# Head of a linear-attention and mixture-of-experts kernel: one sequence's chain first, statistics moved, store landings counted three chunks behind

**Profile.** The page is one execution under the profiler, slowest core; times in us unless marked ns, Lnnn a source line. Parts: engine busy times, 40 slices in busy tenths (PEclk is TensorE's granted clock), DMA queues, the critical chain, the costliest instruction groups (busy, mean ns, idle before and its releaser), DMA issues.

```text
span 356.9 us, 7138 instructions
## 1 busy us (share of the span) xinstructions
PE 285.4 (80%) x2187; PEld 255.5 (72%) x2187; DVE 256.5 (72%) x992; ACT 189.5 (53%) x453; POOL 209.6 (59%) x229
## 2 busy tenths in 40 slices
PE   1967889797979797988769999999999999980000
PEld 1846668786868686865439999999999999970000
DVE  6759858968898888687786777776776776755112
ACT  3562345738383838333417777777777777750000
POOL 4000047547777777777777776777777737756400
PEclk9999989989999999899999999999999999996555
DMA  6789999604141414140251222323323473158788
GB/s 181 236 326 410 351 272 283 203 27 151 61 137 50 133 47 131 36 122 23 82 142 29 66 54 58 105 90 106 105 84 88 140 270 94 45 213 264 270 293 242
DMA packets 56166, 53.70 MB, mean 150 GB/s; under 512 B 6254, under 2 KB 50600, under 8 KB 55104
## 3 DMA queue, kind: packets, MB, share of 16 engines
q1 hardware_dynamic: 35648, 34.21, 29.9%
q0 software_dynamic: 8704, 11.07, 9.8%
q10 hardware_dynamic: 11776, 7.96, 8.0%
HBM read 23.31 MB, written 34.12 MB: 161 GB/s over the span
## 4 chain that ended last, share of the span: by engine, by line
PE 39%; DVE 17%; DMA 17%; issue 12%; POOL 10%; ACT 3%; SPq 1%; POOLq 1%; DVEq 0%; ACTq 0%
DMA shares<-yo,row_tokens 13%; POOL shares L528 10%; PE bank L777 8%; PE bank L615 4%; PE bank L570 3%; PE bank L596 3%; PE bank L633 3%; PE bank L577 3%; DVE top_idx L1179 2%; DMA pair_late<-shares 2%; PE bank L554 2%; PE bank L605 2%; PE bank L679 2%; PE bank L563 2%; PE bank L623 1%
## 5 line engine op out<-in xcount | busy, mean ns | idle before, releaser
L508 POOL DMA_INDIRECT places<-xs,spot x128 | 125.7, 982 | 88.4 <-issue 86.2
L528 POOL DMA_INDIRECT shares<-yo,row_tokens x80 | 79.7, 997 | 37.5 <-issue 17.2
L1421 DVE SCALAR_TENSOR_TENSOR hid_lo<-bank,hid_hi 128x512 fp32r<-128x512 f32 x80 | 55.3, 691 | 20.8 <-ACT hid_hi L1002 19.6
L1002 ACT ACTIVATE hid_hi<-bank 128x512 fp32r<-128x512 f32 x80 | 47.9, 599 | 17.9 <-PE bank L777 13.1
L777 PE MATMUL bank<-rt_hi,w_hi 128*128 128x256 f32 x160 | 48.5, 303 | 0.0
L777 PE MATMUL bank<-hid_hi,w_hi 128*128 128x256 f32 x160 | 48.4, 302 | 0.0
L777 PE MATMUL bank<-hid_hi,w_lo 128*128 128x256 f32 x160 | 45.2, 282 | 0.0
L777 PE MATMUL bank<-rt_hi,w_lo 128*128 128x256 f32 x160 | 45.2, 282 | 0.0
L777 PE MATMUL bank<-hid_lo,w_hi 128*128 128x256 f32 x160 | 45.2, 282 | 0.0
L777 PE MATMUL bank<-rt_lo,w_hi 128*128 128x256 f32 x160 | 45.1, 282 | 0.0
L777 PEld LDWEIGHTS bank<-hid_lo,w_hi 128*128 128x128 f32 x160 | 30.6, 191 | 0.0
(11 more groups left out here) (170 smaller groups left out, 628.2 us busy)
## 6 DMA issues: line engine op xcount, KB each, us to landing
places<-empty SPq DMA_DIRECT2D x8, 765.0 KB, 10.1
xs<-in_L_attn_x_dram SPq DMA_DIRECT2D x8, 512.0 KB, 4.8
shares<-zeros SPq DMA_DIRECT2D x8, 512.0 KB
shares<-xs SPq DMA_DIRECT2D x8, 512.0 KB, 4.3
pair_early<-shares SPq DMA_DIRECT2D x4, 1024.0 KB, 5.1
out_dram<-xs ACTq DMA_DIRECT2D x8, 512.0 KB, 5.2
pair_late<-shares SPq DMA_DIRECT2D x4, 1024.0 KB, 6.8
rows<-places ACTq DMA_DIRECT2D x24, 153.0 KB, 2.2
```

What stands on the lines that cost most here:

```text
L508: g.indirect_dma_start(out=places, out_offset=bass.IndirectOffsetOnAxis(ap=spot[:, b.n, k, t:t + 1], axis=0), in_=xs[:, b.n, t, :], in_off ...
L528: g.indirect_dma_start(out=shares, out_offset=bass.IndirectOffsetOnAxis(ap=row_tokens[:, c % KEPT, k:k + 1], axis=0), in_=yo[:, c % KEPT, ...
L1002: f(hid_hl[0][:, v, 2 * h:2 * h + 2, :].rearrange("p i n -> p (i n)"), bank[2 + 2 * v + h][:], ACT.Relu).then_inc(h_hi_ready, 1)
L1421: v.scalar_tensor_tensor(out=lo, in0=bank[2 + 2 * w + h][:], scalar=0.0, in1=hi.bitcast(F32), op0=ALU.max, op1=ALU.subtract).then_inc(h_lo ...
```

**Old kernel.**

| | us |
|---|---|
| time before, median of 3 | 358.33 (358.32 to 358.42) |
| profiled execution, its own time | 358.6 |
| its span in the trace | 356.9 |
| TensorE busy | 285.4 (80%) |
| VectorE busy | 256.5 (72%) |
| ScalarE busy | 189.5 (53%) |
| GpSimd busy | 209.6 (59%) |

**Task.**

```python
def attn(x, w_qkv, w_out):                      # x is layernorm(x)
    q, k, v = split(x @ w_qkv.T)                # heads of 8
    q, k = elu(q) + 1.0, elu(k) + 1.0
    kv = einsum('bhsd,bhse->bhde', k, v)        # one sum over the whole sequence
    out = einsum('bhsd,bhde->bhse', q, kv) / maximum(q . k.sum(seq), 1e-6)
    return out @ w_out.T
x = x + attn(layernorm(x))

weights = softmax(layernorm(x) @ W_router.T + b_router)      # 8192 x 8
top-2 of each token; for each expert the first 1280 tokens that chose it
hmid = relu(einsum('ceh,ehi->cei', inputs_tokens, experts_inter))   # 128 -> 512
out  = einsum('cei,eih->ceh', hmid, experts_out) * inputs_weights   # 512 -> 128
x = x + scatter_add(out)
```

**Modification.** In the head every engine finishes sequence 0's chain before it works on sequence 1 (orders of TensorE, ScalarE and VectorE below). The layernorm statistics of sequences 3, 4 and 5 leave the head; each of the steps t = 2 to 5 takes some. In sequence 0 VectorE normalises five tiles instead of four, and the second half of `o` uses two banks of its own. The clock-keeping matmuls of the head are fewer. The blank stores are issued ahead of the loads of x 3 to 7. GpSimd counts landings three chunks behind its issues instead of one.

```diff
-HEAD_WARM = (14, 8)
+HEAD_WARM = (8, 4)
+    BEHIND = 3
+        def o_banks(s, c):
+            return [b_k, b_q] if own_banks(s, c) else o_bank
 # SyncE
-            with sp.Fori(1, NB // 2) as i:
-                for u in range(2):
-                    load_x(Seq(i * 2 + u, u, i))
+            load_x(Seq.fixed(2))
             sp.wait_ge(empty_set, 2)
             for e in range(E):
                 sp.dma_start(blank_v[e], ...)
+            for n in range(3, NB):
+                load_x(Seq.fixed(n))
 # GpSimd, after the two indirect DMAs of chunk c
-                if c > 0:
-                    settled(c - 1)
-            settled(CHUNKS - 1)
+                if c >= BEHIND:
+                    settled(c - BEHIND)
+            for c in range(CHUNKS - BEHIND, CHUNKS):
+                settled(c)
 # TensorE, head (after make_g of sequence 0)
-                turn_x(b, 0)
-                keep_clock(6, b_o1)
                 turn_g(a)
-                turn_x(b, 1)
                 make_kv(a)
                 make_o(a, 0)
-                make_k(b, 0)
                 make_o(a, 1)
                 turn_o(a, 0)
                 make_y(a, 0)
-                make_k(b, 1)
                 turn_o(a, 1)
+                turn_x(b, 0)
                 make_y(a, 1)
                 turn_x1(a, 0)
-                make_q(b, 0)
                 turn_x1(a, 1)
                 route(a, 0)
                 route(a, 1)
+                make_k(b, 0)
+                turn_x(b, 1)
+                make_k(b, 1)
+                make_q(b, 0)
+                positions(a)
+                make_q(b, 1)
                 make_g(b, 0)
-                make_q(b, 1)
                 make_g(b, 1)
-                keep_clock(4, b_o1)
-                positions(a)
 # VectorE, head
                 phi_k(a, 0)
                 phi_k(a, 1)
+                newton(a.shift(1 - AHEAD))
+                phi_q(a, 0)
+                centre_router()
                 first_stats(2)
-                phi_q(a, 0)
+                mask_kv(a)
                 phi_q(a, 1)
-                first_stats(3)
-                mask_kv(a)
-                first_stats(4)
                 normalise_o(a, 0)
-                first_stats(5)
-                phi_k(b, 0)
                 normalise_o(a, 1)
                 residual(a, 0)
-                phi_k(b, 1)
                 residual(a, 1)
                 spread(a)
-                phi_q(b, 0)
                 newton(a)
                 choose(a)
+                weigh(a)
+                phi_k(b, 0)
+                find_places(a)
+                phi_k(b, 1)
+                phi_q(b, 0)
                 phi_q(b, 1)
-                weigh(a)
-                find_places(a)
 # VectorE, step t
                 do(normalise_o, 1, 0)
                 if t == 2:
-                    first_stats(6)
+                    first_stats(3)
+                elif t <= 5:
+                    first_stats(t + 2)
                 do(weigh, 2, first=1)
...
                 do(find_places, 2, first=1)
                 if t == 2:
-                    first_stats(7)
+                    first_stats(4)
```

More of the change, by code:

```diff
@@ L302, in k_bank, with own_banks @@
             return b_o0 if c == 1 and isinstance(s.n, int) and s.n == 0 else b_k
+        def own_banks(s, c):
+            return c == 1 and isinstance(s.n, int) and s.n == 0
+        def o_banks(s, c):
+            return [b_k, b_q] if own_banks(s, c) else o_bank
         b_t = [b_t0, b_t1]
@@ L541, in _ @@
             pe.wait_ge(const_done, 8)
+            for k in range(HEAD_WARM[0]):
+                turn(b_o1[:, 0:P], ident[:], ident[:])
             pe.wait_ge(w_in, 3 * ON_QUEUE)
-            turn(b_t0[:, 3 * P:4 * P], w_raw[:, 3, :], ident[:])
+            turn(b_g[:, 3 * P:4 * P], w_raw[:, 3, :], ident[:])
             pe.wait_ge(lift_set, 1)
@@ L546, in _ @@
             for c in range(3):
-                turn(b_t0[:, c * P:(c + 1) * P], w_up[:, c, :], ident[:])
-            turn(b_t1[:, 0:E], wr_raw[:], ident[0:E, 0:E]).then_inc(w_turned, 1)
+                turn(b_g[:, c * P:(c + 1) * P], w_up[:, c, :], ident[:])
+            turn(b_o0[:, 0:E], wr_raw[:], ident[0:E, 0:E]).then_inc(w_turned, 1)
             def turn_x(s, c):
                 pe.wait_ge(xn_ready, s.n * CH + (c + 1))
+                if isinstance(s.n, int) and s.n == 0 and c == 0:
+                    pe.wait_ge(half_normed, 1)
+                if isinstance(s.n, int) and s.n == 1:
+                    if c == 0:
+                        pe.wait_ge(ot_ready[0], 1)
+                    else:
+                        pe.wait_ge(x1t_ready[1], 1)
                 wait(pe, x1t_ready[c], s.n - 1)
@@ L561, in make_k @@
                     wait(pe, phik_ready, s.n * CH + c)
+                if isinstance(s.n, int) and s.n == 1 and c == 0:
+                    pe.wait_ge(o_ready, CH)
                 for k in range(TC):
@@ L593, in make_o @@
                 pe.wait_ge(phiq_ready, s.n * CH + (c + 1))
-                wait(pe, o_ready, s.n * CH + c)
+                if not own_banks(s, c):
+                    wait(pe, o_ready, s.n * CH + c)
                 for k in range(TC):
-                    ins = mm(o_bank[k // 2][:, (k % 2) * 256:(k % 2) * 256 + ON],
+                    ins = mm(o_banks(s, c)[k // 2][:, (k % 2) * 256:(k % 2) * 256 + ON],
                              phiqt[:, s.u, c, k * P:(k + 1) * P], kvn[:], start=True, stop=True)
@@ L601, in turn_o @@
                 pe.wait_ge(o_ready, s.n * CH + (c + 1))
-                wait(pe, xt_ready[c], s.n + 2, NB)
+                if isinstance(s.n, int) and s.n == 0:
+                    pe.wait_ge(xt_ready[c], 1)
+                else:
+                    wait(pe, xt_ready[c], s.n + 2, NB)
                 wait(pe, x1t_ready[c], s.n)
@@ L611, in make_y @@
                     wait(pe, places_read, s.n)
+                    pe.wait_ge(wr_centred, 1)
                 else:
@@ L621, in turn_x1 @@
                 wait(pe, ot_ready[c], s.n + 1)
+                if isinstance(s.n, int) and s.n == 0 and c == 0:
+                    pe.wait_ge(xt_ready[0], 2)
                 for k in range(TC):
@@ L686, in head @@
                 turn_x(a, 1)
+                pe.wait_ge(w_kept, 1)
                 make_k(a, 0)
                 make_k(a, 1)
+                mm(b_y[:, 0:E], ones_f[:], wr_raw_t[:], start=True, stop=True).then_inc(wr_summed, 1)
                 make_q(a, 0)
                 make_g(a, 0)
+                make_g(a, 1)
                 make_q(a, 1)
-                make_g(a, 1)
-                turn_x(b, 0)
-                keep_clock(6, b_o1)
                 turn_g(a)
-                turn_x(b, 1)
                 make_kv(a)
                 make_o(a, 0)
-                make_k(b, 0)
                 make_o(a, 1)
@@ L762, in step @@
                     centre_w1(6)
[L764 to L767, removed]
             for k in range(HEAD_WARM[1]):
@@ L835, in first_norm @@
                 elif isinstance(s.n, int) and s.n == 0:
-                    act.wait_ge(half_normed, 1)
+                    act.wait_ge(half_normed, 2)
                     act.sem_inc(xn_ready, 1)
                     return
-                for j in range(c * TC, (c + 1) * TC):
+                for j in range(c * TC, (c + 1) * TC - (1 if isinstance(s.n, int) and s.n == 0 else 0)):
                     ins = f(xn[:, s.u, j, 0:D - 1], xs[:, s.n, j, 0:D - 1], ACT.Identity,
@@ L922, in head @@
                 keep_xt(a, 1)
-                rough_root(a.shift(1 - AHEAD))
                 exp_k(a, 0)
                 exp_k(a, 1)
-                first_norm(b, 0)
+                rough_root(a.shift(1 - AHEAD))
                 exp_q(a, 0)
-                exp_q(a, 1)
-                keep_xt(b, 0)
-                first_norm(b, 1)
                 keep_g(a)
                 keep_gt(a)
+                exp_q(a, 1)
+                first_norm(b, 0)
+                first_norm(b, 1)
+                keep_ot(a, 0)
+                keep_ot(a, 1)
+                keep_xt(b, 0)
+                keep_x1t(a, 0)
+                keep_x1t(a, 1)
+                rough_root(a)
                 keep_xt(b, 1)
                 exp_k(b, 0)
-                keep_ot(a, 0)
+                exp_logits(a)
                 exp_k(b, 1)
-                keep_ot(a, 1)
-                keep_x1t(a, 0)
                 exp_q(b, 0)
-                keep_x1t(a, 1)
-                rough_root(a)
                 exp_q(b, 1)
-                exp_logits(a)
                 keep_g(b)
@@ L1130, in normalise_o @@
                     nrm[:, c, heads(h)].rearrange("p (k n) -> p k n", k=2),
-                    o_bank[h][:].rearrange("p (k n) -> p k n", n=256)[:, :, D:ON], NORM_MIN, None, ALU.max))
+                    o_banks(s, c)[h][:].rearrange("p (k n) -> p k n", n=256)[:, :, D:ON], NORM_MIN, None, ALU.max))
                     for h in range(2)]
@@ L1138, in normalise_o @@
                     ch.after(inverse[h])
```

(31 more changed lines are left out.)

**Outcome.** The edit cost 1.9% of the run time.

The kernel became slower: 364.98 us against 358.32 us before, medians of 4 runs each, ratio 1.0194 (95% interval 1.0143 to 1.0246). The profiled execution took 365.9 us, with a span of 364.2 us.

A forecast was written before the change was run, and what follows sets the result against it. The prediction took GpSimd to bound the kernel from 75 us on. From 358.3 us it subtracted 9 us of landing waits and 4 us (head 5 us earlier, 1 us back in step 3), giving 345.3 us, range 340 to 352.

The forecast's parts named there:

- The bound: Whole kernel: GpSimd sets the time from 75 us to 335.21 us; TensorE is done by about 321 us.
- The landings, 9 us: GpSimd's scatters: of 12.7 us of waits for landings, 9 us go when counting three chunks behind.
- the 24 us behind the first read of `pair_late`: Kernel's end: the reads of `pair_late` move up with the count, and the 24 us behind them stay.
- The head, 5 us earlier: Head: without three VectorE statistics (4.9 us) and interleaving waits, sequence 1's kv product comes about 5 us earlier than 46.22 us.
- The steps, 1 us back: Step 3: one statistic ahead of sequence 1's places gives 1 us back, leaving 4 us.
- as both hang on the steps: GpSimd's start and TensorE's end: both were to come 4 us earlier alike.
- The prediction's way to a slower kernel: Steps 3 to 5 longer by 1.63 us each, two half-clock stretches, `pair_early` reads delayed: about 361 us; slower got 0.05.
- Its third part, the later count: Tail: later count delays `pair_early` reads into it, while landings prove bound by DMA traffic; part of the 361 us.
- The clock: In the way to a slower kernel: thinner clock-keeping costs two stretches at the lower clock.

**Why the prediction was wrong.**

345.3 us and "faster" were forecast; 364.98 us and slower came out.

*Main cause.* The kernel works in steps, one for each sequence, and the change moved layernorm statistics (1.63 us of VectorE each) out of the head, the start of the kernel, into steps 3, 4 and 5. There they stand ahead of the routing weights, so the routing mask comes late and TensorE, whose `positions` counts it, waits (1.48 us in step 4, 0.92 us in step 5). In steps 4 and 5 TensorE's granted clock was also at 0.50 for nearly 7 us each. Each of the two grew by about 4 us (17.64 to 21.98 and 17.66 to 21.27 us); step 3, with the same statistic at full clock, took 19.15 us where a step at full clock without it takes 17.6 us. With these statistics back in idle places of the head the kernel took 354.4 us, 10.7 us less than after the change; with them in the same steps but behind the places it took 356.55 us, and steps 4 and 5 took 17.80 and 18.06 us. Second comes the head: sequence 1's k product waits 4.38 us for a bank that VectorE frees only behind the routing of sequence 0. Giving it another bank took 7.4 us off the time, to 358.77 us; 4.4 us of that were the head's, and 2.8 us came in step 4. With both repairs together the kernel took 351.54 us, no better than the kernel before with the later count of landings alone (353.15 us).

*The bound.* The prediction said that GpSimd bounds the kernel from 75 us on, as TensorE is done 14 us ahead of the last scatter. For the kernel before that was right. But the 14 us were mostly what the later count gives back: with it alone, on the kernel before, TensorE ended at 320.3 us, the last scatter started at 325.68 us, and GpSimd already waited for the experts' output in the last chunks (4.9 us in seven waits). After the whole change TensorE's first expert product starts at 199.5 instead of 187.0 us, and GpSimd waits 18.8 us in all for the experts' output where it had waited 12.2 us for landings. The bound moved to TensorE.

*The landings, 9 us.* The mechanism was right. With this part alone on the kernel before the last scatter started 9.5 us earlier, 0.5 us of it from an earlier first scatter. What was too large is the gain in time, 5.5 us (359.04 to 353.15 us, ratio 0.9848): the prediction let the 24 us behind the first read of `pair_late` stay, and in the profiled runs they grew from 23.8 to 25.2 us, the stretch behind the last scatter from 21.7 to 23.5 us. Why wasn't tested; reads and stores that fall closer together would do it. The rest of the difference lies between the profiled run, the fastest of its four, and their median. On top of the slower rest of the change the later count was worth nothing that can be measured (364.6 us without it, 364.98 us with it).

*The head, 5 us earlier.* This is the step that failed first. Three statistics were taken off VectorE, and the prediction subtracted them from the start of sequence 1's kv product. That product came 4.8 us later (51.01 against 46.22 us). Sequence 0's chain did gain (kv product at 20.25 instead of 25.65 us), but the gain was spent: in the old order sequence 1's work stands between the parts of sequence 0's, in the new one it comes after them, in a chain of its own with idle TensorE and half clock. With the bank wait gone too the product came at 46.65 us, so the new order gained nothing over the old one even then. Sequence 0's early places have no value either, since GpSimd is through with them long before it can start sequence 1 (a 12.34 us wait ahead of 79.66 us). The code showed the bank wait: `make_k(b, 1)` waits for `phi_k(b, 0)`, and the diff shows what was put ahead of that.

*The steps, 1 us back.* The prediction charged one statistic to the path of sequence 1's places and let GpSimd's start and TensorE's end move alike, "as both hang on the steps". For GpSimd the size was about right: from `choose` of step 3 to sequence 1's first send it took 10.47 us, and 9.19 us with the statistics back in the head. For TensorE it was not. Once GpSimd has sequence 1's places it issues 112 sends in a row, and steps 4 and 5 pass unnoticed by it (145.7 us from there to the first scatter before, 146.0 us after). TensorE takes all of their growth, 8.0 us, which the sum put at nothing. The prediction's way to a slower kernel, longer steps 3 to 5 and stretches at half clock, 361 us, is in these two parts the one that happened, in a size that it had too small; it got 0.05. Its third part, the later count, cost nothing.

*The clock.* The prediction put stretches at half clock down to the thinner clock-keeping. For the steps that fell: with the statistics moved and the clock-keeping left thin, steps 4 and 5 ran at full clock. For the head it wasn't tried. The Trainium skill (TensorE: Matmul & The Clock Gate, HAM oscillation) tells of a loop in which long waits between groups of matmuls brought the low clock, so that each next group started cold. This case's trace agrees with that in the head, where the clock fell within the wait of 4.38 us and was 0.50 from 38 us on; but with that wait cut to 0.67 us the clock was 0.50 from 34 us. In the steps the low clock isn't tied to the mask's wait alone: it came in steps 4 and 5 and not in step 3, which has the same wait, and in step 7, which has none; the kernel before has it in two of its steps too (19.1 us instead of 17.6 us).

What stays open: what brings the clock down in a step wasn't shown; in step 5 it fell just ahead of the mask's wait. Whether the clock-keeping matmuls that were taken from the head would have kept the clock up there wasn't tried. Why the head with the same code had its kv product at 51.01 us in one kernel and at 49.05 us in another wasn't tried either; the windows show other stretches at the lower clock. How much of the head's loss comes from the idle time itself, and how much from the clock, wasn't separated.

**What to carry to other kernels.**

Before work is moved from a busy prologue into a loop, look in the loop not for free time of the engine but for a place at which it waits and nobody waits for what it does next: the same 1.6 us cost 1.5 to 4.3 us a step ahead of the mask and 0.2 to 0.4 us behind the places. Finishing one item's chain first helps only if the next item's start waits for that chain; here the interleaved order did as well even when the serial one was rid of its bank wait. And where one engine is the bound by 14 us, a change that speeds it up and delays the next one must be summed for both ends, since whichever ends later counts.

**What the runs showed of the hardware.**

A statistic of 1.63 us ahead of the mask made one step 1.5 us longer than a step at full clock without it, and the next two 4.3 and 3.6 us longer, with the same instructions. The rest goes with a granted clock of 0.50 for nearly 7 us, at which a q product of 1.02 us takes 1.91 us. A stretch at 0.50 of nearly 7 us cost only 1.5 us in step 7 of the same kernel, from 149 us on, in the part of the step in which TensorE otherwise waits for other engines (0.82 and 1.10 us in the other steps); and with the k product's own bank step 4 had both the statistic and such a stretch and took 19.17 us. So what a stretch at the low clock costs depends on where in a step it falls.

One to three of the last indirect DMA issues on GpSimd took 1.16 to 1.99 us instead of 0.97 us, in every kernel here, at about the time at which VectorE adds the first pairs and TensorE has finished. And in the chain of waits of the kernel before, a scatter's landing took 2.3 us with the queues quiet, 5.2 to 7.1 us with reads of pairs of 1 MB just issued (scatters at 284.55, 315.51 and 335.21 us), and 5.64 us with four stores of 512 KB under way (327.35 us). The Trainium skill (DMA: Bandwidth & Descriptors, Queues, rings and completion order) has each DMA engine take turns between the queues that have work; small stores slowed by large transfers beside them agree with that, but no run here isolates it.
